# Single rows fetched by SyncE at byte offsets that VectorE computes once per layer, twelve per register load, for 29 tiles of layer 2 and 26 of layer 4

## What was changed

In layer 2, 29 groups in place of 19 have a single (every 13th from the 14th, before every 20th from the 20th); in layer 4, 26 in place of 18 (every 11th in place of every 16th). SyncE fetches twelve rows a turn in place of eight, so a single's rows fill 11 turns. In turn 1 of each layer VectorE shifts all row numbers of the singles left, so that they are byte offsets (1,024 or 512 times the row number), and SyncE takes table bytes from there in place of a row by its number; its own waits for the row numbers become VectorE's. The added choice of copying a single in an earlier turn (`lead`) is 0 in both layers.

```diff
--- before.py
+++ after.py
@@ -29,8 +29,7 @@
 BUNDLE = 128
 SPARE_COLS = 8
 OFF_LOAD = 8
-SINGLES = {1: (("sp", 20, 20),), 3: (("sp", 18, 16),)}
-ROW_LOAD = 8
+SINGLES = {1: (("sp", 14, 13, 12, 0),), 3: (("sp", 14, 11, 12, 0),)}
 
 PACKS3 = ((4, 36, 2), (2, 76, 2), (1, 148, 2), (1, 244, 3))
 SLOTS3, NQ3 = 16, 3
@@ -379,8 +378,9 @@
         s_place = sem("s_place")
         s_off = sem("s_off")
         s_rowidx = sem("s_rowidx")
-        s_moved = {(layer, who): [sem(f"s_moved{layer}{who}{k}") for k in range(2)] for layer in SINGLES for who, _, _ in SINGLES[layer]}
-        s_single = {(layer, who): [sem(f"s_single{layer}{who}{k}") for k in range(2)] for layer in SINGLES for who, _, _ in SINGLES[layer]}
+        s_rowoff = sem("s_rowoff")
+        s_moved = {(layer, who): [sem(f"s_moved{layer}{who}{k}") for k in range(2)] for layer in SINGLES for who, *_ in SINGLES[layer]}
+        s_single = {(layer, who): [sem(f"s_single{layer}{who}{k}") for k in range(2)] for layer in SINGLES for who, *_ in SINGLES[layer]}
         s_key3 = sem("s_key3")
         s_key3T = sem("s_key3T")
         s_idx3 = sem("s_idx3")
@@ -860,20 +860,33 @@
                 n_scat.update(n_scat_head)
                 added_before = s_add.value
             n_bc, n_pw, n_oneT, n_expand, n_hid, n_z, n_gate = ({} for _ in range(7))
-            singles, single_of, single_full, n_moved = {}, {}, {}, {}
-            for who, first, step in SINGLES.get(layer, ()):
-                singles[who] = list(range(g0 + first, ng - ROW_LOAD, step))
+            singles, pace, single_of, single_full, n_moved = {}, {}, {}, {}, {}
+            for who, first, step, load, lead in SINGLES.get(layer, ()):
+                singles[who] = list(range(g0 + first, ng - 8, step))
+                pace[who] = load, lead
                 single_of.update((g, (who, j)) for j, g in enumerate(singles[who]))
 
             def single_rows(g):
                 for who in singles:
+                    load, lead = pace[who]
                     for j, at in enumerate(singles[who]):
-                        r0 = (g - (at - P // ROW_LOAD - 1)) * ROW_LOAD
+                        r0 = (g - (at - lead + (-P // load) - 1)) * load
                         if 0 <= r0 < P:
+                            free = None
                             if r0 == 0:
+                                assert s_rowoff.value
                                 single_full[who, j] = s_single[layer, who][j % 2].up(16 * P)
-                            free = n_moved[singles[who][j - 2]] if j > 1 and r0 == 0 else None
-                            plan.append(("single_rows", dict(layer=layer, who=who, j=j, r0=r0, free=free)))
+                                free = n_moved[singles[who][j - 2]] if j > 1 else None
+                            plan.append(("single_rows", dict(layer=layer, who=who, j=j, r0=r0, r1=min(P, r0 + load), free=free,
+                                                             offsets=s_rowoff.value if r0 == 0 else 0)))
+                        if lead and g == at - lead:
+                            single_copy(at)
+
+            def single_copy(g):
+                who, j = single_of[g]
+                n_moved[g] = s_moved[layer, who][j % 2], s_moved[layer, who][j % 2].up(16)
+                plan.append(("single_copy", dict(layer=layer, who=who, j=j, slot=g % slots, t=tiles[g] - 1, free=slot_free.get(g % slots),
+                                                 full=single_full[who, j])))
 
             def gather(g):
                 if g in n_row:
@@ -881,11 +894,8 @@
                 sl = g % slots
                 n_row[g] = s_row[sl].up(16 * (tiles[g] - (g in single_of)))
                 plan.append(("gather", dict(layer=layer, g=g, slot=sl, free=slot_free.get(sl), n=tiles[g] - (g in single_of))))
-                if g in single_of:
-                    who, j = single_of[g]
-                    n_moved[g] = s_moved[layer, who][j % 2], s_moved[layer, who][j % 2].up(16)
-                    plan.append(("single_copy", dict(layer=layer, who=who, j=j, slot=sl, t=tiles[g] - 1, free=slot_free.get(sl),
-                                                     full=single_full[who, j])))
+                if g in single_of and g not in n_moved:
+                    single_copy(g)
 
             def onehot(g):
                 n_one[g] = s_one.up()
@@ -1189,7 +1199,10 @@
             dense3_left = layer == 3
             for turn in range(turns):
                 tails[:] = [tail for tail in tails if next(tail, "end") != "end"]
-                single_rows(g0 + turn)
+                if layer in SINGLES:
+                    single_rows(g0 + turn)
+                    if turn == 1:
+                        plan.append(("single_offsets", dict(layer=layer, at=s_rowoff.up())))
                 for behind, step in steps:
                     if 0 <= turn - behind < ng - g0:
                         step(g0 + turn - behind)
@@ -1400,13 +1413,11 @@
         single_groups, row_at_single = {}, {}
         for layer in SINGLES:
             single_groups[layer] = []
-            for who, first, step in SINGLES[layer]:
+            for who, first, step, *_ in SINGLES[layer]:
                 row_at_single[layer, who] = len(single_groups[layer])
-                single_groups[layer] += range((0, 0, 0, HEAD_END)[layer] + first, ng - ROW_LOAD, step)
-        n_rowidx = 16 * sum(len(groups) for groups in single_groups.values())
+                single_groups[layer] += range((0, 0, 0, HEAD_END)[layer] + first, ng - 8, step)
 
         def sync_program(sp):
-            row_regs = [sp.alloc_register(f"row{k}") for k in range(ROW_LOAD)]
             sp.wait_ge(s_pad.handle, n_pad)
             for i, (c, m) in enumerate(chunks):
                 full = m - 1 if c + m == nb else m
@@ -1514,12 +1525,10 @@
                         t = g * TPG + TPG - 1
                         sp.dma_start(idx_single[1][k:k + 1, :], ins["src"][t * P:(t + 1) * P].rearrange("(o e) -> o e", o=1)
                                      ).then_inc(s_rowidx.handle, 16)
-                    sp.wait_ge(s_rowidx.handle, 16 * len(single_groups[1]))
                 elif kind == "edges_begin" and st["layer"] == 3:
                     for k in range(3):
                         if st["tab"][k]:
                             sp.wait_ge(s_tab[k].handle, st["tab"][k])
-                    sp.wait_ge(s_rowidx.handle, n_rowidx)
                 elif kind == "single_rows" and st["who"] == "sp":
                     layer, j, r0 = st["layer"], st["j"], st["r0"]
                     table, full = tables[layer][0], s_single[layer, st["who"]][j % 2]
@@ -1527,10 +1536,16 @@
                     if st["free"]:
                         sp.wait_ge(st["free"][0].handle, st["free"][1])
                     at = row_at_single[layer, st["who"]] + j
-                    sp.load(row_regs, idx_single[layer][at:at + 1, r0:r0 + ROW_LOAD])
-                    for r in range(ROW_LOAD):
-                        row = sp.snap(row_regs[r], min_val=0, max_val=table.shape[0] - 1)
-                        sp.dma_start(to[r0 + r:r0 + r + 1, :], table[bass.ds(row, 1), :]).then_inc(full.handle, 16)
+                    if st["offsets"]:
+                        sp.wait_ge(s_rowoff.handle, st["offsets"])
+                    size = 4 * table.shape[1]
+                    flat = table.bitcast(mybir.dt.uint8).rearrange("r b -> (r b)")
+                    _, begins = nc.values_load_multi_w_load_instructions(
+                        idx_single[layer][at:at + 1, r0:st["r1"]], engines=[sp.engine], min_val=0, max_val=(table.shape[0] - 1) * size,
+                        skip_runtime_bounds_check_because="a row's number times its size, with numbers as the gathers use them")
+                    for r, begin in enumerate(begins):
+                        sp.dma_start(to[r0 + r:r0 + r + 1, :].bitcast(mybir.dt.uint8),
+                                     flat[bass.ds(begin, size)].rearrange("(o b) -> o b", o=1)).then_inc(full.handle, 16)
                 elif kind == "single_copy" and st["who"] == "sp":
                     layer, j, sl = st["layer"], st["j"], st["slot"]
                     sp.wait_ge(s_single[layer, st["who"]][j % 2].handle, st["full"])
@@ -1964,6 +1979,14 @@
                             out=x[:, c + j, :], in0=rself[:, c + j, :], scalar=nrm[:, c + j:c + j + 1], in1=x[:, c + j, :],
                             op0=ALU.mult, op1=ALU.add)
                     last.then_inc(s_node.handle, 1)
+                elif kind == "single_offsets":
+                    layer = st["layer"]
+                    n = len(single_groups[layer])
+                    dve.wait_ge(s_rowidx.handle, 16 * sum(len(single_groups[k]) for k in SINGLES if k <= layer))
+                    shift = (4 * tables[layer][0].shape[1]).bit_length() - 1
+                    assert 4 * tables[layer][0].shape[1] == 1 << shift
+                    v = idx_single[layer][0:n, :].bitcast(U32)
```

(1 more changed line is left out.)

## The program it belongs to

```python
def _L1_gnn_ref(x, src, dst, W1, b1, W2, b2, W4, b4):          # layer 2
    theta = x[dst] - x[src]
    w = jax.nn.sigmoid(jax.nn.relu(theta @ W1 + b1) @ W2 + b2)
    agg = jax.ops.segment_sum(w * theta, dst, num_segments=n_nodes)
    indeg = jax.ops.segment_sum(jnp.ones((dst.shape[0], 1), x.dtype), dst, num_segments=n_nodes)
    return agg + indeg * (x @ W4 + b4)

def _L3_gnn_ref(feat, weight, loop_weight, norm, src, dst, etypes):   # layer 4
    all_h = jnp.einsum('ni,rio->rno', feat, weight)
    h = jax.ops.segment_sum(all_h[etypes, src] * norm, dst, num_segments=feat.shape[0])
    return h + feat @ loop_weight
...
h = jnp.maximum(_layernorm(x, axis=-1), 0.0)
x = x + _L1_gnn_ref(h, src, dst, ...)
```

## Where the time went without the edit

| | |
|---|---|
| median of 3 timed runs | 5199.56 us (5193.86 to 5201.55) |
| profiled execution, its own time | 5203.18 us |
| span of the profiled execution | 5200.9 us |
| granted TensorE clock, mean | 0.854 |
| busy: PE | 3831.0 us (74%) |
| busy: GpSimd (POOL) | 3626.3 us (70%) |
| busy: VectorE (DVE) | 2942.5 us (57%) |
| busy: ScalarE (ACT) | 1574.2 us (30%) |
| the chain that ended last | POOL 44%, PE 25%, issue 16%, DVE 9% |

### Profiler output for the unedited kernel

How to read it: one execution, slowest core, us unless ns; L and a number is a source line. 1 busy time by engine, 2 the same in 40 slices (tenths; PEclk the granted TensorE clock), 3 DMA queues, 4 the chain that set the end, 5 groups by cost and what they waited for, 6 DMA issues and landing times.

```text
span 5200.9 us, 90088 instructions
## 1 busy us (share of the span) xinstructions
PE 3831.0 (74%) x22383; PEld 2948.3 (57%) x22393; DVE 2942.5 (57%) x9882; ACT 1574.2 (30%) x5791; POOL 3626.3 (70%) x3862
## 2 busy tenths in 40 slices
PE   3889999665565565666566488879899999999544
PEld 2345555555555555555556455545677777777543
DVE  7998876565556566666666744444544444332332
ACT  5555544433333333333343401133112222221000
POOL 5355553577777777777777477757777777777776
PEclk7799999788778778778877799989999999998655
DMA  4234444555555555555555565556222222222222
GB/s 125 71 124 131 144 146 140 156 165 160 159 163 161 162 160 164 161 162 164 161 164 163 155 200 192 197 179 244 61 53 53 53 53 53 53 52 54 55 74 55
DMA packets 319322, 668.55 MB, mean 129 GB/s; under 512 B 77939, under 2 KB 169762, under 8 KB 309330
## 3 DMA queue, kind: packets, MB, share of 16 engines
q0 software_dynamic: 153664, 365.93, 26.2%
q1 hardware_dynamic: 163122, 295.92, 17.1%
q10 hardware_dynamic: 2016, 0.92, 0.1%
HBM read 545.42 MB, written 113.38 MB: 127 GB/s over the span
## 4 chain that ended last, share of the span: by engine, by line
POOL 44%; PE 25%; issue 16%; DVE 9%; DMA 2%; ACT 2%; DVEq 1%; SPq 1%; ACTq 0%; POOLq 0%
POOL rows L1611 36%; POOL third L1611 8%; PE ps L2801 6%; PE ps L2696 4%; PE ps L2708 4%; PE ps L2786 3%; PE ps L2759 3%; DVE tmp L2095 2%; PE ps L2766 1%; PE ps L2645 1%; DVE oneh L2004 1%; DVE turned_words L2096 1%; DVE rows L2096 1%; ACT h L1786 1%; DMA rows<-tab_h,idx_src 1%
## 5 line engine op out<-in xcount | busy, mean ns | idle before, releaser
L1611 POOL DMA_INDIRECT rows<-tab_rel,third x1185 | 1170.9, 988 | 361.3 <-issue 355.5
L1611 POOL DMA_INDIRECT rows<-tab_hp,idx_src x1107 | 1065.8, 963 | 341.2 <-issue 334.7
L1611 POOL DMA_INDIRECT rows<-tab_h,idx_src x790 | 772.4, 978 | 540.5 <-PE ps L2766 274.8
L2824 PE MATMUL ps<-third 128*128 128x128 f32 x3126 | 594.8, 350 | 711.7 <-DVE third L2125 711.2
L2824 PEld LDWEIGHTS ps<-third 128*128 128x128 f32 x3126 | 512.5, 249 | 781.7 <-DVE third L2125 781.2
L1834 ACT ACTIVATE turned_words<-turned_words 128x128 f32<-128x128 f32 x1563 | 463.0, 297 | 1227.5 <-DVE turned_words L2140 1218.0
L2801 PE MATMUL ps<-third,h 128*128 128x385 bf16 (+1 forms) x3626 | 744.4, 336 | 44.0 <-DMA h<-cnt_d 23.9
L2759 PE MATMUL ps<-oneh,rows 128*128 128x128 f32 x2406 | 400.1, 319 | 243.0 <-DMA rows<-tab_rel,third 140.6
L2759 PEld LDWEIGHTS ps<-oneh,rows 128*128 128x128 f32 x2406 | 351.3, 224 | 306.5 <-issue 163.2
L2801 PEld LDWEIGHTS ps<-third,h 128*128 128x128 bf16 x3626 | 352.0, 100 | 294.2 <-issue 31.8
L1611 POOL DMA_INDIRECT third<-tab_hp,idx_src x437 | 421.2, 964 | 133.2 <-issue 131.7
(11 more groups left out here) (305 smaller groups left out, 5687.9 us busy)
## 6 DMA issues: line engine op xcount, KB each, us to landing
third<-dst_flat SPq DMA_DIRECT2D x390, 256.0 KB
cnt_d<-h SPq DMA_DIRECT2D x37, 1568.0 KB, 5.8
h<-cnt_d SPq DMA_DIRECT2D x37, 1568.0 KB, 7.2
third<-tab_hp SPq DMA_DIRECT2D x2432, 1.0 KB
key<-tab_rel SPq DMA_DIRECT2D x2304, 0.5 KB
tab_rel<-third SPq DMA_DIRECT2D x49, 512.0 KB, 3.3
rows<-tab_rel,third POOLq DMA_INDIRECT x1185
rows<-tab_hp,idx_src POOLq DMA_INDIRECT x1107
```

Of the source, the lines that this page charges most:

```text
L1611: pool.indirect_dma_start(out=to[:, t, 0:n], out_offset=None, in_=table[:, :], in_offset=bass.IndirectOffsetOnAxis(ap=idx[:, col:col + 1], ...
L2824: last = pe.matmul(ps_t[sl][:, t * P:(t + 1) * P], onehT[:, sl, t * P:(t + 1) * P], pwin[:, st["v"] % 2, :], start=True, stop=True)
```

## Expected

GpSimd's gathers were taken to pace layers 2 and 4; 18 fewer save 23 us from 5199.6 us, giving 5177 us if SyncE keeps up. Predicted 5178 us, range 5167 to 5222 us.

## On the chip

New time over old: 0.9975, so close to no change.

The change takes the median from 5199.74 us to 5187.85 us (20 runs each). The ratio is 0.9975, with a 95% interval of 0.9969 to 0.9982: about 12 to 13 us less, where 22.5 to 23 us were to be had from 18 gathers. The profiled execution of the kernel after spans 5192.3 us.

A forecast was written before the change was run, and what follows sets the result against it.

The forecast's parts named there:

- the sum: Whole kernel: 5199.6 us less 23 us for gathers taken off GpSimd in layers 2 and 4, giving 5177 us.
- each of them costs its full time on the path: Layers 2 and 4: ten gathers at 1.26 us and eight at 1.31 us leave GpSimd, all on the path, 23 us.
- what the change adds: Start of layers 2 and 4: one small VectorE operation each, where gathers run ahead, under 1 us.
- Does SyncE keep up?: SyncE in layers 2 and 4: a row takes 0.33 to 0.36 us against about 0.36 and 0.35 us allowed, just fitting.
- a multiplication and a copy of a register: SyncE's register work for each row: the new address form saves these two, 0.06 to 0.1 us of a row.
- The load: SyncE's load of row numbers in layer 4: about 0.8 us each, 11 in a period.
- the forecast bound of 55 us: Layer 4: a period of 11 turns, 43 tiles, is some 55 us of GpSimd, within which SyncE must finish.
- The rival: SyncE in layers 2 and 4: rows stay at 0.42 us, adding 437 us, up to 5614 us; slower had 0.23.
- VectorE's operation: Start of layers 2 and 4: one small operation per layer, two in all, under 1 us.

## Review

### Why the prediction was right in its direction and nearly twice too large in its sum

**The time.** Forecast were 5178 us, in a range from 5167 to 5222 us, faster; the change measured 5187.85 us against 5199.74 us. The direction and the range hold; the gain is about 12 us where the sum had 23 us.

**The main cause of the gain: 18 gathers fewer on GpSimd, which paces layers 2 and 4.** The prediction said that each of them costs its full time on the path, and this step was right. GpSimd does 315 and 304 gathers in 400 us, as before (317 and 305). Over the profiles of three kernels with the old counts and three with the new ones, layer 2's gathers took 1956.1 and 1944.6 us in the mean, layer 4's 1533.1 and 1523.6 us: 11.5 + 9.5 = 21 us, where 12.6 + 10.5 = 23 us were forecast. Single profiles scatter by some us around these means. With the new addresses and the old counts the kernel took 5204.0 us, ratio 1.0009, so the form of the address by itself gains nothing.

**The step that failed: what the change adds.** The prediction said that beside the gathers it only adds one small VectorE operation per layer, "under 1 us". It left out that every single also costs one DMA on SyncE that loads its row numbers, and that eight more of these for layer 4 (26 for 18) stand between layers 3 and 4, in SyncE's list ahead of the 13 stores of `h` to the table that GpSimd's next gathers read. They make the block of these loads 16.6 us long in place of 12.2 us. GpSimd's wait for the stores grew from 30.1 to 35.0 us, and the stretch from layer 2's last gather to layer 4's first from 726.5 to 732.0 us. That these loads cost time there is shown from both sides: with all 26 moved behind the stores, the changed kernel took 5179.52 us against 5202.95 us (ratio 0.9955, where the change has 0.9975), with that wait at 29.5 us and the stretch at 724.5 us; and 32 more of them in the kernel before cost 16.8 us (5219.71 us), with the wait at 49.5 us. The 23.4 us of the first are not a proof of the forecast 23 us: its interval reaches from 16 to 31 us, and 2 us of its shorter stretch come from the 18 loads that stood there before the change. The missing term measures about 5.5 us, half of what the sum had too much. The step failed because added work was looked for only in the two stages where the singles are fetched, while a part of the change acts in a third.

**Does SyncE keep up?** The prediction took 0.33 to 0.36 us for a row and said that it just fits. A row takes 0.32 to 0.33 us. The 0.06 to 0.1 us that it saves were to be a multiplication and a copy of a register: one register operation a row (44 ns and its gap) went away and with it 0.09 us, but the small MOVE stayed. The load was mis-sized: the prediction took 0.8 us, its price for eight numbers, for twelve, and in layer 4 a load costs 1.09 us by the same reckoning, (45.75 / 110 - 0.325) x 12. Over 11 loads that is 3.2 us too little, over 128 rows 0.35 us in place of 0.325 us is 3.2 us too much. The two cancel by luck, and a single takes 54 to 55 us of SyncE in layer 4, as the forecast bound of 55 us wanted. With the singles' rows fetched by one DMA from fixed rows, so that SyncE had next to nothing to do, the kernel still took 5186.09 us, so SyncE's tightness is not what the gain lacks (a difference of 1.8 us is not resolved). The rival, that a row would stay at 0.42 us, was priced at up to 5614 us. The old address form with the new counts took 5726.96 us in a single run, with SyncE 51% of the chain, so that condition was the right one to watch, and its price of 437 us was too low by about a fifth. The part for layer 4 was right (234 us priced, 230 us measured), that for layer 2 too small (203 and 309 us): a single took 75 us of SyncE there and not 71 us.

**VectorE's operation.** The prediction gave it under 1 us. It takes 0.2 us, but stands behind other work in VectorE's list, and SyncE waited 33.6 us for it at the start of layer 4. That was not foreseen and costs nothing measurable: with it issued ahead of the gathers that GpSimd makes just before layer 4's own, the kernel took 5186.24 us, 1.6 us under the change.

**What stays open.** The stages give -11.5 - 9.5 + 5.5 = -15.5 us and the timed medians -12 us. The rest is as large as one profile differs from another of the same code in layer 2 (1943.3 us and 1947.7 us). In the 1947.7 us one, GpSimd waited 2.1 us for TensorE at 1050.6 us, 1.8 us more than its usual pause, and its gathers were 3 us longer in sum. The form of the address may cost some of it: the new form with the old counts took 4.6 us more than the kernel before, with an interval from 0 to 9 us, and its layer 4 was 5.6 us longer in its one profile. Nor is it shown why layer 4 gained only 5.1 us in the profile with fixed rows. Ten more loads of row numbers at the start of layer 2 (29 in 8.6 us for 19 in 5.6 us) may have a part in it; that was not tried alone.

### What to carry to other kernels

When a change moves work from the bounding engine to an idle one, list everything that is issued once for each unit moved, the setup loads too, and find where in each engine's list it stands: here eight small loads in a stretch far from the two stages took 5 us of 23 us. What stands ahead of a store is hidden only as long as the store's data are not ready: the first 18 loads of row numbers cost about 2 us in all (the stretch was 726.5 us with them and 724.5 us with none), and each further one about its own 0.6 us, while behind the stores all 26 were free. Before trusting that a helper engine keeps up, divide its time per unit by the bounding engine's; here it was 98 to 99%, and a tenth of a microsecond a row decided between 12 us gained and 528 us lost.

### What was not expected of the hardware

- A load of twelve values from SBUF to SyncE's registers took 0.96 us in the median, one of eight 0.73 us (with the old and with the new form of the address). An estimate from these two medians is 0.06 us a value over a fixed part near 0.3 us. The shortest load was 0.53 us in each kernel; the one after has loads of eight too, for the last rows of each tile. The Trainium skill, "DMA: Bandwidth & Descriptors", section "Latency and other measured facts", gives a floor of about 600 ns for a `tensor_load`; the medians here lie above it and the shortest a little below.
- A DMA that gathers 128 single words, one from each partition's row in DRAM (`key<-parked_rel`), held SyncE for 0.60 us (0.64 us from one to the next, 20.45 us for 32). One of 512 contiguous bytes at a fixed address (`key<-in_src`) held it for 0.25 us (0.30 us from one to the next, 29 in 8.59 us), and a row of 512 contiguous bytes at a register's address for 0.225 us, without the register work around it.
- A table store of `h` held SyncE for 0.81 us in the median and the last one landed in 3.6 us when the stores came one behind another after the number loads; spaced out as `h` was made, 0.37 us and 2.1 us. What makes the difference is not shown.
- One register operation of 44 ns a row, with its gap 0.09 us, was a fifth of SyncE's time for a row.
